# A linear attention layer and a gated feed-forward on eight cores: x' of the first window made on TensorE, the order of SP's loads at the join, and finer steps in the last tiles

## Chip, cores and metric

One Trainium2 chip, 8 cores, one element of the batch on each, no traffic between cores. The metric is the device time in microseconds (us) of the slowest core, as the median of several executions.

## What is computed

For each of the 8 batch elements, x is [4096, 1024] in f32, all weights are [1024, 1024]:

```python
q = softmax(x @ Wq, axis=-1)            # over the features
k = softmax(x @ Wk, axis=-2)            # over the 4096 tokens
v = x @ Wv
ctx = (k.T @ v) / 8                     # [1024, 1024]
y = (q @ ctx / 1024) @ Wo + bo
x = layernorm(x + y)
x_prev = shift x down by one token
xr = mu_r * x + (1 - mu_r) * x_prev;  xk = mu_k * x + (1 - mu_k) * x_prev
out = sigmoid(xr @ W_r.T) * (relu(xk @ W_k.T) ** 2 @ W_v.T)
x = layernorm(x + out)
```

The two layernorms have no scale and shift.

## The kernel before, in words

The kernel is written with one program for each engine and semaphores between them; each engine runs its list in order. The 4096 tokens are 8 windows of 512 (`NW`, w), a window is 4 tiles of 128 tokens (`NT`, t), and the 1024 features are 8 chunks of 128 (c, i, m). The host gives x in both layouts, `x` (tokens on the partitions) and `xT` (features on the partitions), in f32.

**Phase 1** works on G = softmax(k).T @ x, so that v is never made. Its steps are s = 8 w + c. `k_step` (L354) multiplies eight chunks of wk and xT into a bank of PSUM [128 features, 512 tokens]; VectorE's `k_max` keeps a running maximum over the tokens; ScalarE's `k_exp` makes exp in bf16 with its sum; TensorE transposes it back (`k_transpose`, L365); ScalarE evicts that (`k_evict`); four steps later (`LAG` = 4) `g_step` (L380) multiplies it with the plain x in bf16 (`xn`), and VectorE's `g_add` rescales and adds it into `g_acc`. TensorE's order in a step is g_step(s - 4), k_step(s), k_transpose(s - 1). At s = 32 the product P = Wv Wo is put in (`p_product`, L395).

Buffers that cast (f32 in HBM, bf16 in SBUF) are loaded by POOL's queue: `xt` (xT) and `xn` (x), two buffers each, and all weights. At the start POOL issues: a quarter of xT of window 0 (`load_first(0)`), wk's first piece, three quarters of xT, three pieces of wk, `xn` of window 0, four pieces of wk, xT of window 1; then the memsets and selects that make the identities `id_b` and `id_f`, then x of window 1. The later xT and x are released by the counts of finished k_steps and g_steps.

**The join.** G is scaled (`g_scale`, L626 on ScalarE and L790 on VectorE, count `gsa` and `gsv`), transposed (`g_transpose`, L412), evicted (`gt_evict`, L633 and L795, taking turns) and multiplied with P into M (`m_product`, L429), eight times; the halves are evicted by ScalarE (`m_evict`, L639) and VectorE (L800). Among these lie the first q window (`q_tile`, L462, `q_max`, `q_exp`, L649). exp(q) is transposed by DMA: SP's queue waits for exp of each tile and issues a DMA transpose to `qT` (`transpose_q`, L228). SP's list at the join is: the four transposes of window 0, wait for the scaling of G, x in f32 of windows 0 and 1 (`load_x`, L206, four DMAs each into `xw`), wait for the last `g_transpose`, x of window 2, transposes of window 1. VectorE's list in the loop over c = 0 to 7 has the adds of bo to these tiles:

```python
for c in range(8):
    if c in (2, 4, 6):
        gt_evict(c + 1)
    m_evict(c)
    if 3 <= c < 7:
        add_bo(0, c - 3)
    if c >= 4:
        add_bo(1, c - 4)
```

`add_bo` (L814) waits until all four tiles of its window are there.

**Phase 2** goes over the windows: u = exp(q) M (`u_tile`, L483), divided by the sum of exp and added to x in `xw` (L828), layernorm, transposes in f32 to features (L499), mixes with the shifted tokens, the three feed-forward products (L517, L536, L547), `z_tile` (L890, L895: two operations that gate and add), `z_stats` (L903 two half statistics, L908 their aggregate, L912 and L913 minus the mean and variance plus eps), for two tiles at a time GpSimd's power -0.5 (`rstd2`, L323) and product (L325), ScalarE's `out_apply` (L680) and SP's store of the tile (L213). In the last window this chain is what follows the last matmul.

Of the kernel before, what the change touches and what calls it, by code (L numbers as in the profile page):

```python
# [12 lines left out]
D = 1024  # L13
# [14 lines left out]
def build_nc():  # L28
# [51 lines left out]

    xw = [f32(f"xw{i}", [96, 112, 80][i], NT * D) for i in range(3)]
# [67 lines left out]
    l_first = [sem(f"l_first{i}") for i in range(4)]  # L149
# [19 lines left out]
    siv = sem("siv")  # L169
    pmm = sem("pmm"); pev = sem("pev")  # L170
# [14 lines left out]
    vb2 = sem("vb2"); va2 = sem("va2"); vv2 = sem("vv2"); gp2 = sem("gp2"); pw2 = sem("pw2"); oap = sem("oap")  # L185

# [16 lines left out]
    def sync_program(e):  # L203
# [28 lines left out]
        transpose_q(0)  # L232
# [3 lines left out]
        load_x(0)  # L236
        load_x(1)
# [11 lines left out]
        store(NW - 1)  # L249
        for i in range(3):  # L250
            e.wait_ge(sto[i], 64 * len(range(i, NW, 3)))


    def gpsimd_program(e):
# [9 lines left out]
        def load_wk(c):  # L264
            e.dma_start(out=wk[:, c * D:(c + 1) * D], in_=wk_h[:, c * D:(c + 1) * D]
                        ).then_inc(l_wk[c], 16)

        def load_first(i):
            e.dma_start(out=xt[0][:, 2 * i * T:2 * (i + 1) * T],
                        in_=xT_h[0][:, 2 * i * T:2 * (i + 1) * T]).then_inc(l_first[i], 16)  # L270

        load_first(0)
        load_wk(0)
        for i in range(1, 4):
            load_first(i)
        for c in range(1, 4):
            load_wk(c)
        load_xn(0)
        for c in range(4, 8):
            load_wk(c)  # L280
        load_xt(1)
# [7 lines left out]
                        channel_multiplier=1).then_inc(ini, 1)  # L289
        load_xn(1)  # L290
# [36 lines left out]

        load_xq(0)
# [4 lines left out]
        for w in range(NW):  # L333
            if 1 <= w < NW - 1:
                rstd1(w + 1)
            rstd2(w, 0)
            if w + 3 < NW:
                load_xq(w + 3)
            rstd2(w, 1)


    def tensor_program(e):
        def k_step(s):
            w, c = s // 8, s % 8
            if w == 0:
                e.wait_ge(l_wk[c], 16)
            elif c == 0:
                e.wait_ge(l_xt[w % 2], xt_loaded(w))
            if s >= 2:
                e.wait_ge(kex, s - 1)  # L350
            for i in range(8):
                if s == 0 and i % 2 == 0:
                    e.wait_ge(l_first[i // 2], 16)
                m = e.matmul(bank(s % 2), wk[:, c * D + 128 * i:c * D + 128 * (i + 1)],  # L354
                             xt[w % 2][:, i * T:(i + 1) * T], start=(i == 0), stop=(i == 7))
            m.then_inc(kmm, 1)

        def k_transpose(s):
            if s == 0:
                e.wait_ge(ini, 5)  # L360
            e.wait_ge(kex, s + 1)
            if s >= 2:
                e.wait_ge(tev, s - 1)
            for t in range(NT):
                m = e.transpose(bank_bf(2 + s % 2)[:, t * 128:(t + 1) * 128],  # L365
                                kx[s % 8][:, t * 128:(t + 1) * 128], id_b[:])
            m.then_inc(tmm, 1)

        def g_step(s):
            w, c = s // 8, s % 8  # L370
            if c == 0:
                e.wait_ge(l_xn[w % 2], 16 * (w // 2 + 1))
# [226 lines left out]
    def scalar_program(e):  # L599
        def k_exp(s):  # L600
# [144 lines left out]
        out_apply(NW - 1, 3)  # L745


    def vector_program(e):
        def k_max(s):
# [147 lines left out]
        def z_stats(w, t):  # L897

            for j in (2 * t, 2 * t + 1):
                if j == 0 and w >= 1:  # L900
                    e.wait_ge(va2, NT * w)
                e.wait_ge(zev, 8 * w + j + 1)
                e.bn_stats(bs2[:, 6 * j:6 * (j + 1)],  # L903
                           xw[w % 3][:, j * 512:(j + 1) * 512]).then_inc(vb2, 1)
# [4 lines left out]
            if t % 2:  # L909
                m, r = mv2[w % 2][:].rearrange("p (t s) -> p t s", s=2), slice(t - 1, t + 1)  # L910
# [3 lines left out]

        for s in range(NS + LAG):
            if s >= LAG:
# [22 lines left out]
        for c in range(8):  # L939
# [3 lines left out]
            if 3 <= c < 7:  # L943
                add_bo(0, c - 3)
# [23 lines left out]
        for w in range(NW):  # L968
# [102 lines left out]
```

## Time and profile before

| | us |
|---|---|
| median of 3 runs | 928.65 (928.19 to 929.04) |
| the profiled execution, its own time | 930.27 |
| its span, slowest core (core 5) | 928.7 |
| spans of the eight cores | 926.4 to 928.7 |
| TensorE busy in the span | 885.0 (95%) |
| VectorE, ScalarE, GpSimd busy | 597.5, 378.6, 49.5 |
| mean granted TensorE clock, core 5 | 0.993 |

The profile is one execution, recorded on core 5, the slowest; times in it run from the core's first instruction. A row of the timeline gives the start, how long the run of like instructions takes, engine, line, operation and tiles, their number, and in brackets how long the engine stood idle before it and what released it. PE is TensorE, DVE VectorE, ACT ScalarE, POOL GpSimd; SPq is SP's sequencer, which issues DMAs.

### The profile page before, as it was taken

To read this page: it belongs to the slowest core of one execution; us is meant where nothing else is said; L and a number is where in the kernel's file an instruction comes from. 1 tells how busy PE (TensorE), PEld (TensorE's weight loads), DVE (VectorE), ACT (ScalarE), POOL (GpSimd) and SP (SyncE) were. 2 spreads that over 40 slices of the span, in tenths; PEclk is the share of its full clock that TensorE was granted. 3 is DMA by queue.
4 is the path that set the end of the run, shared out by engine and by line. 5 is a ranking of instruction groups with operands and counts; after the bars stand their busy time and mean duration, and the time that the engine had idled before them with its cause. 6 is when DMAs were issued, how large, how long until landed. Compare 5 with 4: busy or idle time off the path is not lost.

```text
span 928.7 us, 13693 instructions; the slowest of 8 cores (926.4 to 928.7 us)
## 1 busy us (share of the span) xinstructions
PE 885.0 (95%) x4416; PEld 423.0 (46%) x4416; DVE 597.5 (64%) x1004; ACT 378.6 (41%) x825; POOL 49.5 (5%) x90
## 2 busy tenths in 40 slices
PE   3999999999999988999999999999999999989995
PEld 1444444444444433445445445445444444435442
DVE  0466640666665366677777767778768778786754
ACT  1344443444444302545516426335435444417443
POOL 3000000000000000000100100100000000000000
PEclk9999999999999999999999999999999999999998
DMA  9979997599501932200630450460270280022022
GB/s 126 157 112 157 152 155 118 74 143 148 85 8 35 236 94 41 50 1 2 144 128 1 90 183 1 63 210 1 41 232 1 25 217 32 15 32 91 1 91 91
DMA packets 51204, 83.19 MB, mean 90 GB/s; under 512 B 37568, under 2 KB 37568, under 8 KB 47424
## 3 DMA queue, kind: packets, MB, share of 16 engines
q0 software_dynamic: 5904, 39.85, 27.9%
q1 hardware_dynamic: 45232, 42.48, 16.0%
q8 instruction: 37, 0.61, 0.3%
q14 instruction: 31, 0.25, 0.1%
HBM read 97.00 MB, written 16.78 MB: 123 GB/s over the span
## 4 chain that ended last, share of the span: by engine, by line
PE 86%; DVE 4%; DMA 3%; issue 3%; POOL 1%; ACT 1%; SPq 1%; ACTq 0%; DVEq 0%; POOLq 0%
PE pd L517 12%; PE pd L380 12%; PE pd L462 12%; PE pd L483 11%; PE pd L354 11%; PE pd L547 10%; PE pd L536 10%; PE pd L395 3%; PE pd L499 3%; DMA xn<-x 2%; PE pd L365 1%; DVE xw L857 1%; DMA xw<-x 1%; PE pd L429 1%; POOL rs L317 1%
## 5 line engine op out<-in xcount | busy, mean ns | idle before, releaser
L354 PE MATMUL pd<-xt,wk_sb 128*128 128x512 bf16 x512 | 124.6, 386 | 14.5 <-DMA wk_sb<-wk 11.1
L380 PE MATMUL pd<-xn,kn 128*128 128x512 bf16 x512 | 120.8, 379 | 3.1 <-DMA xn<-x 1.5
L483 PE MATMUL pd<-m_sb,qT 128*128 128x512 bf16 x512 | 114.6, 383 | 7.4 <-ACT qn L649 3.4
L536 PE MATMUL pd<-wr_sb,xr 128*128 128x512 bf16 x512 | 121.0, 379 | 0.0
L547 PE MATMUL pd<-wv_sb,ka 128*128 128x512 bf16 x512 | 121.0, 379 | 0.0
L462 PE MATMUL pd<-wq_sb,xq 128*128 128x512 bf16 x512 | 112.3, 379 | 1.0 <-DVE xw L828 1.0
L517 PE MATMUL pd<-xk,wk_sb 128*128 128x512 bf16 x512 | 112.0, 379 | 0.0
L773 DVE SCALAR_TENSOR_TENSOR g_acc<-g_acc,al,pd 128x512 f32<-128x512 f32 x112 | 82.6, 746 | 40.4 <-PE pd L380 29.1
L698 ACT ACTIVATE th<-pd 128x512 f32<-128x512 f32 x64 | 38.4, 601 | 131.2 <-PE pd L536 131.2
L615 ACT ACTIVATE kn<-pd 128x512 bf16<-128x512 bf16 x64 | 38.2, 597 | 122.7 <-PE pd L365 122.7
L354 PEld LDWEIGHTS pd<-xt,wk_sb 128*128 128x128 bf16 x512 | 50.0, 99 | 77.7 <-issue 19.6
L483 PEld LDWEIGHTS pd<-m_sb,qT 128*128 128x128 bf16 x512 | 50.0, 98 | 68.4 <-issue 11.1
L649 ACT ACTIVATE qn<-pd,nmx 128x1024 bf16<-128x1024 f32 x32 | 35.7, 1114 | 103.7 <-DVE nmx L808 103.7
L547 PEld LDWEIGHTS pd<-wv_sb,ka 128*128 128x128 bf16 x512 | 50.1, 98 | 60.4 <-issue 0.4
L517 PEld LDWEIGHTS pd<-xk,wk_sb 128*128 128x128 bf16 x512 | 50.0, 98 | 60.5
L462 PEld LDWEIGHTS pd<-wq_sb,xq 128*128 128x128 bf16 x512 | 50.0, 98 | 59.6 <-issue 1.5
L536 PEld LDWEIGHTS pd<-wr_sb,xr 128*128 128x128 bf16 x512 | 50.1, 98 | 50.7
L756 DVE TENSOR_REDUCE nmt<-pd 128x1 f32<-128x512 f32 x56 | 38.7, 692 | 53.6 <-PE pd L354 53.6
L380 PEld LDWEIGHTS pd<-xn,kn 128*128 128x128 bf16 x512 | 47.3, 98 | 49.8 <-issue 4.2
L828 DVE SCALAR_TENSOR_TENSOR xw<-pd,rq,xw 128x512 f32<-128x512 f32 x64 | 47.6, 745 | 30.1 <-PE pd L483 29.8
L868 DVE SCALAR_TENSOR_TENSOR xr<-pd,mur_sb,hr 128x512 bf16<-128x512 f32 x64 | 48.0, 749 | 25.0 <-ACT hk L674 24.6
L890 DVE SCALAR_TENSOR_TENSOR th<-th,pd 128x512 f32<-128x512 f32 x64 | 43.8, 684 | 31.0 <-PE pd L547 30.9
(77 smaller groups left out, 931.8 us busy)
## 6 DMA issues: line engine op xcount, KB each, us to landing
xw<-x SPq DMA_DIRECT2D x32, 512.0 KB, 7.5
out<-xw SPq DMA_DIRECT2D x32, 512.0 KB, 3.1
xn<-x POOLq DMA_DIRECT2D x8, 1024.0 KB, 11.1
xq<-xT POOLq DMA_DIRECT2D x8, 1024.0 KB, 10.2
xt<-xT POOLq DMA_DIRECT2D x7, 1024.0 KB, 13.6
wk_sb<-wk POOLq DMA_DIRECT2D x8, 256.0 KB, 19.4
wavT_sb<-wavT POOLq DMA_DIRECT2D x1, 2048.0 KB, 23.9
wo_sb<-wo POOLq DMA_DIRECT2D x1, 2048.0 KB, 36.3
```

What stands on the lines that cost most here:

```text
L354: m = e.matmul(bank(s % 2), wk[:, c * D + 128 * i:c * D + 128 * (i + 1)], xt[w % 2][:, i * T:(i + 1) * T], start=(i == 0), stop=(i == 7))
L380: m = e.matmul(bank(4 + 2 * (s % 2) + h), kn[s % 8][:, t * 128:(t + 1) * 128], xn[w % 2][:, t * D + 512 * h:t * D + 512 * (h + 1)], start= ...
L462: m = e.matmul(bank(q_pair(t) + h), xq[:, i * T + 128 * t:i * T + 128 * (t + 1)], wq[:, i * D + 512 * h:i * D + 512 * (h + 1)], start=(i = ...
L483: m = e.matmul(bank(2 + h), qT[:, d * T + 128 * t:d * T + 128 * (t + 1)], m_sb[:, d * D + 512 * h:d * D + 512 * (h + 1)], start=(d == 0), ...
L517: i = e.matmul(bank(kf_bank(m)), wk2[:, k * D + 128 * m:k * D + 128 * (m + 1)], xk[:, k * T:(k + 1) * T], start=(k == 0), stop=(k == 7))
L536: m = e.matmul(bank(4 + j % 2), xr[w % 2][:, k * T + 128 * t:k * T + 128 * (t + 1)], wr[:, k * D + 512 * h:k * D + 512 * (h + 1)], start=( ...
L547: m = e.matmul(bank(6 + j % 2), ka[:, k * T + 128 * t:k * T + 128 * (t + 1)], wv2[:, k * D + 512 * h:k * D + 512 * (h + 1)], start=(k == 0 ...
L756: e.tensor_reduce(nmt[:, s % 2:s % 2 + 1], bank(s % 2), AX.X, ALU.max, negate=True).then_inc(vmx, 1)
L773: e.scalar_tensor_tensor(g, g, al[w % 2][:, c:c + 1], b, ALU.mult, ALU.add).then_inc(gac, 1)
L828: e.scalar_tensor_tensor(xs, bank(2 + h), rq[w % 2][:, t:t + 1], xs, ALU.mult, ALU.add).then_inc(uev, 1)
L868: e.scalar_tensor_tensor(xr[w % 2][:, c * T:(c + 1) * T], h, mur[:, c:c + 1], hr[c % 2][:, 0:T], ALU.mult, ALU.add)
L890: e.scalar_tensor_tensor(th[j % 4][:], th[j % 4][:], 1.0, bank(6 + j % 2), ALU.add, ALU.mult).then_inc(zt, 1)
```

## The change

- The first window's casting loads are gone, and wk's. SP loads x of window 0 and wk plain in f32 at the very start (`x_f`, four tiles; `wk_f`, eight pieces). TensorE transposes each tile of x in f32 into a pair of PSUM banks (`x_transpose`), ScalarE and VectorE evict two tiles each into `xt` in bf16, ScalarE casts x into `xn`, VectorE casts wk (`wk_cast`), two pieces ahead and one in each of the steps 1 to 6.
- POOL issues xT of window 1 only after wk's fifth piece has landed, behind its memsets and selects.
- At the join SP issues x of window 0 ahead of the transposes of exp(q), and the adds of bo of window 0 move up by one iteration.
- In the last window the statistics of a half tile are made right after its `z_tile`; the last two tiles have variances, power and apply each on its own, and the last tile is applied by VectorE in two halves, each with its store.

```diff
+    x_f = [f32(f"x_f{t}", 4 * t, D) for t in range(NT)]
+    wk_f = [f32(f"wk_f{c}", 48 + 4 * c, D) for c in range(8)]
...
         def store(w):
-            for t in range(NT):
+            for t in range(NT if w < NW - 1 else NT - 1):
...
+        for t in range(NT):
+            e.dma_start(out=x_f[t][:], in_=x_h[0][:, t * D:(t + 1) * D]).then_inc(l_x0[t], 16)
+        for c in range(8):
+            e.dma_start(out=wk_f[c][:], in_=wk_h[:, c * D:(c + 1) * D]).then_inc(l_wk[c], 16)
...
-        transpose_q(0)
 
         e.wait_ge(gsa, 4)
         e.wait_ge(gsv, 4)
         load_x(0)
+        transpose_q(0)
         load_x(1)
...
         store(NW - 1)
+        for h in range(2):
+            e.wait_ge(olast, h + 1)
+            e.dma_start(out=out_h[N - 128:N, 512 * h:512 * (h + 1)],
+                        in_=xw[(NW - 1) % 3][:, 3 * D + 512 * h:3 * D + 512 * (h + 1)]
+                        ).then_inc(sto[(NW - 1) % 3], 16)
...
-        load_first(0)
-        load_wk(0)
-        for i in range(1, 4):
-            load_first(i)
-        for c in range(1, 4):
-            load_wk(c)
-        load_xn(0)
-        for c in range(4, 8):
-            load_wk(c)
-        load_xt(1)
         e.memset(id_b[:], 1.0).then_inc(ini, 1)
...
+        e.wait_ge(l_wk[4], 16)
+        load_xt(1)
         load_xn(1)
...
+        def rstd2_last():
+
+            w = NW - 1
+            for t in (2, 3):
+                n = 2 * w + t
+                e.wait_ge(vv2, n)
+                e.tensor_tensor(rs2[w % 2][:, t:t + 1], ve2[w % 2][:, t:t + 1], mhalf[:, t:t + 1],
+                                ALU.pow).then_inc(gp2, 1)
+                if t == 2:
+                    e.wait_ge(gp2, n)
+                    e.tensor_tensor(nmr2[w % 2][:, t:t + 1], nm2[w % 2][:, t:t + 1],
+                                    rs2[w % 2][:, t:t + 1], ALU.mult).then_inc(pw2, 1)
...
+        def x_transpose(t):
+
+            if t == 0:
+                e.wait_ge(ini, 5)
+            e.wait_ge(l_x0[t], 16)
+            for i in range(8):
+                m = e.transpose(pair(2 * t)[:, i * 128:(i + 1) * 128],
+                                x_f[t][:, i * 128:(i + 1) * 128], id_f[:])
+            m.then_inc(ftm, 1)
+
         def k_step(s):
             w, c = s // 8, s % 8
             if w == 0:
-                e.wait_ge(l_wk[c], 16)
+                e.wait_ge(cwk, c + 1)
...
+            if s == 0:
+                e.wait_ge(fta, 2)
+                e.wait_ge(ftv, 2)
...
+        for t in range(NT):
+            x_transpose(t)
         for s in range(NS + LAG):
...
+        x_cast(0)
+        x_evict(1)
+        x_cast(1)
+        x_evict(3)
+        x_cast(2)
+        x_cast(3)
         for s in range(NS + 1):
...
         out_apply(NW - 1, 2)
-        out_apply(NW - 1, 3)
...
+        def last_apply():
+            w, t = NW - 1, NT - 1
+            e.wait_ge(gp2, 2 * w + 3)
+            for h in range(2):
+                xs = xw[w % 3][:, t * D + 512 * h:t * D + 512 * (h + 1)]
+                e.tensor_scalar(xs, xs, mv2[w % 2][:, 2 * t:2 * t + 1], rs2[w % 2][:, t:t + 1],
+                                ALU.subtract, ALU.mult).then_inc(olast, 1)
+
+        x_evict(0)
+        x_evict(2)
+        wk_cast(0)
+        wk_cast(1)
         for s in range(NS + LAG):
+            if 1 <= s < 7:
+                wk_cast(s + 1)
...
-            if 3 <= c < 7:
-                add_bo(0, c - 3)
+            if 2 <= c < 6:
+                add_bo(0, c - 2)
...
                 for j in range(2, 8):
                     z_tile(w, j)
+                    z_bn(w, j)
                     if j % 2:
-                        z_stats(w, j // 2)
+                        z_aggr(w, j // 2)
+                last_apply()
                 continue
```

`z_bn` is the half-tile statistics and `z_aggr` the rest of the former `z_stats`; in the last window `z_aggr` makes minus the mean and the variance for tiles 2 and 3 one by one.

## Rows read from the trace of the kernel before

**Rows 1.** Waits of TensorE over the span: engine, line, awaited: us in total, times, longest.

```profile
PE pd L429 <- DVE gt L795: 4.0, 2, 2.1
```

**Rows 2.** Timeline of TensorE, start of phase 1.

```profile
16.25 1.01 PE L354 MATMUL pd<-xt,wk_sb 128*128 128x512 bf16 x2 [1.15 <-DMA xt<-xT]
18.57 3.34 PE L354 MATMUL pd<-xt,wk_sb 128*128 128x512 bf16 x8 [1.31 <-DMA wk_sb<-wk]
21.75 0.39 PE L365 MATMUL pd<-id_b,kx 128*128 128x128 bf16 x4
...
27.70 1.89 PE L380 MATMUL pd<-xn,kn 128*128 128x512 bf16 x8 [1.53 <-DMA xn<-x]
...
31.37 1.89 PE L380 MATMUL pd<-xn,kn 128*128 128x512 bf16 x8
```

**Rows 3.** Timeline of ScalarE, its first instructions.

```profile
18.15 1.28 ACT L605 ACT_TABLE_LOAD   x1 [18.15 <-DVE nm L753]
19.45 0.69 ACT L605 ACTIVATE kx<-pd,nm 128x512 bf16<-128x512 f32 x1
```

**Rows 4.** Stretches: length, engines' busy us (count), granted clock, DMA share, GB/s.

```profile
5.00:10.00 5.00, 0.25 (x1) 0.14 (x2) 0.00 (x0) 0.00 (x0) 4.86 (x13) 1.00 1.00 118
10.00:15.00 5.00, 2.69 (x6) 0.27 (x4) 0.00 (x0) 0.00 (x0) 0.77 (x2) 1.00 1.09 144
```

**Rows 5.** Timelines of VectorE, ScalarE, TensorE at the join: scaling of G, transposes in f32.

```profile
286.38 0.75 DVE L790 TENSOR_SCALAR gs<-g_acc,sinv 128x1024 bf16<-128x1024 f32 x1
...
291.59 1.14 ACT L626 ACTIVATE gs<-g_acc,sinv 128x1024 bf16<-128x1024 f32 x1
...
369.00 0.63 PE L499 MATMUL pd<-id_f,xw 128*128 128x128 f32 x4 [1.60 <-DVE xk L870]
```

**Rows 6.** Instructions on tile xw: count, duration ns min/median/max, starts.

```profile
L857 DVE TENSOR_SCALAR xw<-xw,mv,rs x32: 804/807/814, 357.4 to 844.0; 128x1024 f32<-128x1024 f32 x32
```

**Rows 7.** Line L256, xT of windows 1 to 7: issue to landing.

```profile
DMA to landing us min/median/max: 11.0/13.6/32.0
```

**Rows 8.** Timelines of SP, VectorE and TensorE at the join, in order of time.

```profile
304.81 23.65 SPq L206 DMA_DIRECT2D xw<-x  x12
...
315.75 3.62 PE L429 MATMUL pd<-p_sb,gt 128*128 128x512 bf16 x16
...
319.67 1.23 DVE L814 TENSOR_TENSOR xw<-xw,bo_b 128x1024 f32<-128x1024 f32 x1 [3.41 <-DMA xw<-x]
...
321.75 3.61 PE L429 MATMUL pd<-p_sb,gt 128*128 128x512 bf16 x16 [1.94 <-DVE gt L795]
...
326.39 1.23 DVE L814 TENSOR_TENSOR xw<-xw,bo_b 128x1024 f32<-128x1024 f32 x1 [3.17 <-DMA xw<-x]
...
330.40 0.68 DVE L795 COPY gt<-pd 128x1024 bf16<-128x1024 bf16 x1
...
331.33 5.30 PE L429 MATMUL pd<-p_sb,gt 128*128 128x512 bf16 x16 [2.08 <-DVE gt L795]
...
337.58 13.97 PE L483 MATMUL pd<-m_sb,qT 128*128 128x512 bf16 x64 [0.94 <-DVE m_sb L800]
```

**Rows 9.** Stretch at the last product of the join, columns as in rows 4.

```profile
333.00:338.00 5.00, 4.06 (x13) 1.43 (x12) 2.21 (x3) 0.60 (x1) 0.00 (x0) 0.74 0.48 195
```

**Rows 10.** Timelines of VectorE, GpSimd, ScalarE and SP after the last matmul.

```profile
918.54 0.69 DVE L890 SCALAR_TENSOR_TENSOR th<-th,pd 128x512 f32<-128x512 f32 x1 [1.97 <-PE pd L547]
919.33 0.69 DVE L895 SCALAR_TENSOR_TENSOR xw<-th,xw 128x512 f32<-128x512 f32 x1
919.94 1.28 DVE L903 BATCH_NORM_STATS2 bs<-xw 128x6 f32<-128x512 f32 x2
...
922.02 0.70 POOL L323 TENSOR_TENSOR rs<-ve,mhalf 128x2 f32<-128x2 f32 x1 [12.30 <-DVE ve L913]
...
923.15 2.37 ACT L680 ACTIVATE xw<-xw,nmr,rs 128x1024 f32<-128x1024 f32 x2 [5.70 <-POOL nmr L325]
...
924.46 1.46 SPq L213 DMA_DIRECT2D out<-xw  x2
```

More of the change, by code:

```diff
@@ L148, in build_nc @@
     l_xt = [sem("l_xt0"), sem("l_xt1")]
-    l_first = [sem(f"l_first{i}") for i in range(4)]
+    l_x0 = [sem(f"l_x0{t}") for t in range(NT)]
     l_wk = [sem(f"l_wkc{i}") for i in range(8)]
@@ L169, in build_nc @@
     siv = sem("siv")
+    ftm = sem("ftm")
+    fta = sem("fta"); ftv = sem("ftv")
+    cxn = sem("cxn")
+    cwk = sem("cwk")
     pmm = sem("pmm"); pev = sem("pev")
@@ L185, in build_nc @@
     vb2 = sem("vb2"); va2 = sem("va2"); vv2 = sem("vv2"); gp2 = sem("gp2"); pw2 = sem("pw2"); oap = sem("oap")
+    olast = sem("olast")
     def xt_loaded(w):
@@ L249, in sync_program @@
         store(NW - 1)
+        for h in range(2):
[3 more added lines that the diff above has]
+                        ).then_inc(sto[(NW - 1) % 3], 16)
         for i in range(3):
-            e.wait_ge(sto[i], 64 * len(range(i, NW, 3)))
+            last = 16 if i == (NW - 1) % 3 else 0
+            e.wait_ge(sto[i], 64 * len(range(i, NW, 3)) + last)
     def gpsimd_program(e):
@@ L338, in gpsimd_program @@
                 load_xq(w + 3)
-            rstd2(w, 1)
+            if w < NW - 1:
+                rstd2(w, 1)
+        rstd2_last()
     def tensor_program(e):
+        def x_transpose(t):
[6 more added lines that the diff above has]
+            m.then_inc(ftm, 1)
         def k_step(s):
@@ L350, in k_step @@
                 e.wait_ge(kex, s - 1)
+            if s == 0:
+                e.wait_ge(fta, 2)
+                e.wait_ge(ftv, 2)
             for i in range(8):
-                if s == 0 and i % 2 == 0:
-                    e.wait_ge(l_first[i // 2], 16)
                 m = e.matmul(bank(s % 2), wk[:, c * D + 128 * i:c * D + 128 * (i + 1)],
@@ L358, in k_transpose @@
         def k_transpose(s):
-            if s == 0:
-                e.wait_ge(ini, 5)
             e.wait_ge(kex, s + 1)
@@ L370, in g_step @@
             w, c = s // 8, s % 8
-            if c == 0:
-                e.wait_ge(l_xn[w % 2], 16 * (w // 2 + 1))
+            if s == 0:
+                e.wait_ge(cxn, NT)
+            elif c == 0:
+                e.wait_ge(l_xn[w % 2], 16 * (w // 2 + w % 2))
             e.wait_ge(tev, s + 1)
@@ L599, in scalar_program, with x_evict, x_cast @@
     def scalar_program(e):
+        def x_evict(t):
+            e.wait_ge(ftm, t + 1)
+            e.activation(xt[0][:].rearrange("p (i n) -> p i n", i=8)[:, :, 128 * t:128 * (t + 1)],
+                         pair(2 * t).rearrange("p (i n) -> p i n", i=8), ACT.Copy, bias=0.0,
+                         scale=1.0).then_inc(fta, 1)
+        def x_cast(t):
+            e.wait_ge(l_x0[t], 16)
+            e.activation(xn[0][:, t * D:(t + 1) * D], x_f[t][:], ACT.Copy, bias=0.0,
+                         scale=1.0).then_inc(cxn, 1)
         def k_exp(s):
@@ L744, in scalar_program, with x_evict, wk_cast @@
         out_apply(NW - 1, 2)
-        out_apply(NW - 1, 3)
     def vector_program(e):
+        def x_evict(t):
+            e.wait_ge(ftm, t + 1)
+            e.tensor_copy(xt[0][:].rearrange("p (i n) -> p i n", i=8)[:, :, 128 * t:128 * (t + 1)],
+                          pair(2 * t).rearrange("p (i n) -> p i n", i=8)).then_inc(ftv, 1)
+        def wk_cast(c):
+            e.wait_ge(l_wk[c], 16)
+            e.tensor_copy(wk[:, c * D:(c + 1) * D], wk_f[c][:]).then_inc(cwk, 1)
         def k_max(s):
@@ L895, in z_tile, with z_bn, z_aggr @@
             e.scalar_tensor_tensor(xs, th[j % 4][:], 0.5, xs, ALU.mult, ALU.add).then_inc(zev, 1)
[L897 to L904, printed above, removed]
+        def z_bn(w, j):
+            if j == 0 and w >= 1:
+                e.wait_ge(va2, NT * w)
+            e.wait_ge(zev, 8 * w + j + 1)
+            e.bn_stats(bs2[:, 6 * j:6 * (j + 1)],
+                       xw[w % 3][:, j * 512:(j + 1) * 512]).then_inc(vb2, 1)
+        def z_aggr(w, t):
             if t == 0 and w >= 2:
@@ L908, in z_stats @@
             e.bn_aggr(mv2[w % 2][:, 2 * t:2 * t + 2], bs2[:, 12 * t:12 * t + 12]).then_inc(va2, 1)
-            if t % 2:
-                m, r = mv2[w % 2][:].rearrange("p (t s) -> p t s", s=2), slice(t - 1, t + 1)
+            single = w == NW - 1 and t >= 2
+            if t % 2 or single:
+                m, r = mv2[w % 2][:].rearrange("p (t s) -> p t s", s=2), slice(t if single else t - 1, t + 1)
                 e.wait_ge(va2, NT * w + t + 1)
@@ L913, in z_stats @@
                 e.tensor_scalar(ve2[w % 2][:, r], m[:, r, 1], EPS, None, ALU.add).then_inc(vv2, 1)
+        def z_stats(w, t):
+            z_bn(w, 2 * t)
+            z_bn(w, 2 * t + 1)
+            z_aggr(w, t)
+        def last_apply():
[9 more added lines that the diff above has]
+        wk_cast(1)
         for s in range(NS + LAG):
+            if 1 <= s < 7:
+                wk_cast(s + 1)
             if s >= LAG:
```

6 lines of the change are left out of this document (removed).

## The prediction

> **What bounds the kernel now.** I read the page first (TensorE is busy for all but some 44 us of the span), then the waits of TensorE, the timeline of its first 30 us, and the timelines around the join of the two phases and around the end. In the steady part nothing waits: one step of phase 1 starts 3.67 us after the other (27.70 and 31.37 [rows 2]). So the time is the steady stream plus what TensorE loses at three places, and the change touches just these.
>
> Start: the eight matmuls of the first step are broken up by four arrivals of xT; the last two begin at 16.25 [rows 2]. The next eight take 3.34 us, 0.43 each, where later ones take 0.216 (1.73 us for eight, as the starts show): TensorE at 1.2 instead of 2.4 GHz [rows 2], although the column of the granted clock reads 1.00 at the start [rows 4]. The first product of G begins at 27.70, after 1.53 us of waiting for the plain copy of x [rows 2].
>
> Join: x of window 0 is issued behind four DMA transposes, at 304.81, and VectorE stands in the first add of bo for it until 319.67 [rows 8]. Two evictions that TensorE waits for are queued behind such an add: 4.0 us in two waits [rows 1]. The product after the second wait takes 5.30 us instead of 3.62, in a stretch with a mean granted clock of 0.74 [rows 8, 9].
>
> End: after the last matmul a chain of some ten microseconds runs through VectorE, GpSimd, ScalarE and the store [rows 10].
>
> **Part 1, the start.** Removed: 13 casting loads of POOL (1 MB of bf16 for xT, 2 MB for wk, 1 MB for x, each read as twice that). Added: 12 plain loads on SP's queue, 0.5 MB each; four go ahead of wk. Bytes read before the first step can be complete fall little (2.6 MB, as before), but the plain copy of x no longer costs a load: 2.1 MB fewer are read before the first product of G. The rate: in before 118 GB/s land from 5 to 10 us and 144 from 10 to 15, in bf16, so 236 and 288 read [rows 4]. I take 300 for plain loads and keep 236 as the slow bound. Loads start to move 1.4 us after their issue; issued by SP at 1.6, the four tiles of x (2.1 MB) take 7.0 us from 3.0: the last is there at 10.0, wk's first piece at 11.8, and every further one 1.75 later.
>
> TensorE's transposes of a tile: eight of the kind that now runs four to a group in f32; a group takes 0.63 us [rows 5], so two take some 1.1, or 1.9 at the low clock. The last group ends at 11.9. ScalarE's eviction of it, 128x1024 from f32 to bf16, is nearest to its scaling row of 1.14 us [rows 5]: 13.1. VectorE's cast of wk is nearest to its 0.75 us row of the same shape [rows 5]: 12.6, hidden. First step at 13.2. Its eight matmuls I cost at the low clock (3.4 us, as the row at 18.57), since nothing ahead of it fills TensorE: 16.6. From the step's end to ScalarE's start were 0.9 us (16.25 + 1.01 to 18.15 [rows 2, 3]), exp and its accumulator read are 0.9 [rows 3]: 18.4; the second step, of which I take half at the low clock, ends about 19.0, and the first transpose of K follows. (All of it low: 20.0, and the part gives 3.3.) From there to the first product of G before needed 27.70 - 1.53 - 21.75 = 4.4 us [rows 2]. So 19.0 + 4.4 = 23.4, against 27.70: **4.3 us** gained.
>
> The bounds. With both steps at full clock the transpose of K comes at 16.9 and G at 21.3: gain 6.4. With loads at 236 GB/s x is there at 11.9, the first step at 15.1, and wk's third and fourth pieces, whose casts now stand in VectorE's order ahead of the next maximum, at 18.6 and 20.8; G starts at about 25.8: gain 1.9. ScalarE's table load of 1.28 us stands just ahead of the first exp now [rows 3]; as Copy runs first in the new order I put the load there, where nothing waits. If a second one came before exp it would cost up to 1.3. ScalarE's four casts of x (4 x 1.14) end at 15.4, ahead of the first exp, and are hidden; later than 18 they would push it. VectorE's six other casts add 0.75 us to steps of 3.67 us in which it has over 1.5 us free: hidden. xT of window 1 is now issued only after wk's fifth piece, at about 19, and x of window 1 behind it; needed four steps of 3.67 and one product of 1.73 after that of G: 23.4 + 16.4 = 39.8. Its row lands in 13.6 in the median, 11.0 to 32.0 [rows 7]: about 33, hidden by 7 us.
>
> On the queue, a rule against the change: the Trainium skill (DMA: Bandwidth & Descriptors, Issuing engines are not separate DMA queues) says that loads issued by SP and by POOL share the same engines, so moving them to SP buys issue time and no bandwidth; by it alone the part would give what the slow bound gives. The trace of before has no plain load at its start to show it. On the table: the Trainium skill (ScalarE: Activation LUTs, Table sets) says that copy is in every set, and its section on the cost of a load adds 1.38 us of draining to the 1.28, an estimate of 2.7 for a switch. The row agrees on 1.28 [rows 3]; were the set loaded for Copy not the one with exp, exp would end at 21.1 and the part give 2.2.
>
> **Part 2, the join.** x of window 0 (4 DMA issues) moves in SP's queue ahead of the four transposes of q. It waits only for the scaling of G, whose last piece on ScalarE ends at 292.73 [rows 5], so it is issued at 292.8, 12 us earlier. Its 2.1 MB take 7.0 us at 300 GB/s, and some 3 more beside the transposes; it lands by about 303, 8 us ahead of the first add of bo, which moves up by one iteration (c = 2, about 312). The transposes go later by at most the load; they are needed only by the first product with M, at 331 at the earliest, over 20 us on. x of window 1 is issued at 304.8, where x of window 0 was, so it lands at 319.6 at the latest. The first add that reads it comes at c = 4: VectorE reaches it at 321.3 (the product of 315.75 is that of c = 4 [rows 8], 3.45 long with its eviction from 319.5: 0.6, and one add of 1.2). Margin 1.7 us.
>
> Without the waits: the products start at 315.75, 319.65, 323.55, 327.0. VectorE before the last: eviction at 323.4, two adds 2.3, eviction of the transpose 0.7, hand-over 0.25: 327.2. A wait of 0.2 remains. The last product then ends at 330.8 and the first with M starts 0.95 later, at 331.75, against 337.58 [rows 8]: **5.8 us**. This holds the 4.0 of waits, less 0.2, and 1.7 to 2 of low clock. Bounds: 3.0, if x of window 1 comes 3 us after its need and a wait and part of the low clock return; 5.9 at the top. Everything behind keeps its distance to TensorE, so I shift it unchanged.
>
> **Part 3, the end.** Now statistics run tile by half tile, so one of the two at 919.94 is gone from the chain; the last one must wait for its sum: 919.33 + 0.79 (the distance at which the sum follows the product, 918.54 to 919.33) = 920.12, where before the second ran from 920.55. Gain 0.43. The power in GpSimd works on one column: its row is 0.70 for two [rows 10]; I take 0.53, an estimate between that and nothing saved. The second GpSimd operation and ScalarE's two applies (2.37 us) leave the chain. Worked out: the last statistics end at 920.8; from there to GpSimd's start before needed 0.8 (921.22 to 922.02 [rows 10]), so 921.6 to 922.1; VectorE's two half applies from 922.25, at half of the 0.807 us row each [rows 6]: 922.7 and 923.05. The last store is issued at 923.1 instead of 925.6 (the last of the two in rows 10, which start at 924.46), and is half as large. The end was 3.1 us after the issue; two halves with all 512 KB counted from the first one give 922.8 + 3.1 = 925.9 against 928.7: **2.8 us**. Bounds: 2.4 (each small store with a latency of its own) and 3.2.
>
> **Sum.** 4.3 + 5.8 + 2.8 = 12.9. The profiled execution took 930.27 (span 928.7 and 1.6 around it), so it would take 917.4; the median of the runs shown is 928.65, 1.6 less, so it becomes 915.75, say **915.8**. All other instructions are the same. A change under 0.2% (1.9 us) can't be told from none.
>
> **Rivals.** (a) The first loads run at the slow bound, 236 GB/s: 1.9 + 5.8 + 2.8 = 10.5, 918.2. For it: that is the rate that the first 10 us of before show, on all cores at once [rows 4]. Against it: plain loads in the join land two tiles in some 15 us beside other transfers. 25 in 100.
> (b) x of window 1 comes late at c = 4, as its load starts behind the last transpose exactly as before; the margin is 1.7 us. 4.3 + 3.0 + 2.8 = 10.1, 918.6. 10 in 100.
> (c) The full clock from the first step on: 6.4 + 5.8 + 2.8 = 15.0, 913.7. For it: TensorE transposes from 5 us on, with short gaps; against it, four groups of 1.1 us leave it idle for a third of the time. 12 in 100.
> (d) Slower: the first loads run at the slow bound, and xT of window 1, whose issue now hangs on them, comes late. wk's fifth piece lands at 3.0 + 4.7 MB at 236 GB/s = 23; the load issued then shares the engines with three pieces of wk and the next x, and with its longest row, 32.0 [rows 7], lands at 55, where the step that reads it is due at 25.8 + 16.4 = 42.2. The stall of 12.8 and a low clock behind it (1.7, as in rows 2 for eight matmuls) stand against the 10.5 of (a): 4.0 lost, 932.6. It decides from a landing of some 28 us on. Against it: only one load of seven can be that longest row, and the median is 13.6. 3 in 100.
> (e) The start gives nothing, as evictions, casts and maxima, all on two engines, take what the loads gain: 5.8 + 2.8 = 8.6, 920.0. 7 in 100.
> The forecast itself, all three parts with the start between 3 and 5.5: 43 in 100.
>
> **The numbers.** The forecast's own range is 914 to 917.5. With (a), (b) and (c) it covers some 89 in 100; the 8 in 10 reach from 913.3 to 919.2. Faster by over 0.2%: all but (d) and small unforeseen losses, 0.95; within 0.2%: 0.02; slower: 0.03.
>
> **What would show it.** First step of phase 1 at 13.2 (12.9 to 15.1); its eight matmuls 1.7 or 3.4 us; first product of G at 23.4 where it was 27.70; one table load, ahead of the first cast; no wait for xT of window 1. At the join no wait of TensorE on VectorE above 0.3 us, no stretch under 1.00 there, and the first product with M 16.0 us after the product of c = 4 begins (331.75 - 315.75), where it was 21.8. At the end 7.4 us from the last gating product's start to the end of the span, where it is 10.2. Wrong would make it: loads of plain x far slower than 236 GB/s, a late xT of window 1, or a stall later in phase 2 that the earlier loads bring.

## The result, and the profile after

The changed kernel is slower: 938.69 us in the median (936.14 to 940.86), against 928.65; the ratio is 1.0107, with a 95% interval of 1.0065 to 1.0148. Forecast were 915.8 us and 0.986. Some executions of any kernel here are slow at a low granted clock on one die, and all medians and ratios of this document leave them out (with them the two medians are 939.78 and 928.85).

The first view is the list of the cores' spans. Before they lay within 2.3 us; now they lie 20 us apart, and the shortest is near the forecast:

```profile
core 0: 936.5 us, clock 0.983
core 1: 919.3 us, clock 0.991
core 2: 932.8 us, clock 0.987
...
core 4: 918.8 us, clock 0.995
core 5: 938.9 us, clock 0.982
core 6: 918.9 us, clock 0.995
```

In the next execution it was core 1 that took 936.6 us and core 5 918.9. All cores run the same program on loads of the same size, so something happens by chance, often enough that in each of the three executions at least one of eight has it. For each core I cut the span at two events, the first product of G (G0) and the first product with M (M0):

| us | G0 | M0 - G0 | end - M0 | span |
|---|---|---|---|---|
| before, core 5 (slowest) | 27.70 | 309.88 | 591.12 | 928.7 |
| before, all cores | 26.30 to 27.70, mean 27.01 | 307.99 to 309.88 | 591.06 to 591.78 | 926.4 to 928.7 |
| forecast | 23.4 | 304.05 | 588.3 | 915.8 |
| after, core 5 (slowest) | 25.79 | 323.99 | 589.12 | 938.9 |
| after, core 4 | 24.60 | 304.04 | 590.16 | 918.8 |
| after, all cores | 23.78 to 26.14, mean 25.02 | 304.03 to 323.99 | 589.03 to 591.57 | 918.8 to 938.9 |

So the loss is in the join, and only on some of the cores: M0 - G0 is 304.03 to 304.05 on three, 307.9 and 310.5 on two, and 319 to 324 on three. SP's timeline for core 5, the whole join and then a closer window:

```profile
290.94 2.69 SPq L214 DMA_DIRECT2D xw<-x  x4
293.73 35.17 SPq L240 DMA_TRANSPOSE qT<-qn  x4
328.95 4.14 SPq L214 DMA_DIRECT2D xw<-x  x8
```

```profile
301.45 18.08 SPq L240 DMA_TRANSPOSE qT<-qn  x1
```

The third transpose keeps SP's sequencer for 18.08 us; in the steady part one takes 1.22. x of window 1 stands behind it and is issued at 328.95, where x of window 0 was issued at 304.81 before [rows 8]. On core 4 of the same execution the four take 15.28:

```profile
289.76 1.77 SPq L214 DMA_DIRECT2D xw<-x  x4
291.62 15.28 SPq L240 DMA_TRANSPOSE qT<-qn  x4
306.96 15.48 SPq L214 DMA_DIRECT2D xw<-x  x8
```

Who waits for it is in VectorE's and TensorE's timelines of core 5 (start, length, line, tiles, wait before it):

```profile
337.26 1.22 DVE L869 TENSOR_TENSOR xw<-xw,bo_b 128x1024 f32<-128x1024 f32 x1 [17.88 <-DMA xw<-x]
...
342.38 6.46 PE L457 MATMUL pd<-p_sb,gt 128*128 128x512 bf16 x16 [17.13 <-DVE gt L850]
349.78 13.97 PE L511 MATMUL pd<-m_sb,qT 128*128 128x512 bf16 x64 [0.94 <-DVE m_sb L855]
```

It is the same chain as in [rows 8], add of bo, eviction of the transpose, product, but with 17.1 us where there were 1.9 and 2.1, and with the last product at half speed behind it (6.46 us for sixteen matmuls).

What the DMA engines did meanwhile, in stretches of core 5 (columns as in [rows 4]: the last two are the engines' busy share and GB/s):

```profile
295.00:300.00 5.00, 5.00 (x25) 2.29 (x24) 2.33 (x3) 1.39 (x3) 0.53 (x1) 1.00 0.96 306
300.00:305.00 5.00, 5.00 (x31) 2.53 (x30) 1.01 (x2) 3.13 (x5) 0.00 (x0) 1.00 2.02 168
305.00:310.00 5.00, 5.00 (x37) 2.76 (x36) 1.53 (x3) 0.60 (x1) 0.00 (x0) 1.00 0.75 56
...
315.00:320.00 5.00, 5.00 (x31) 2.52 (x30) 2.90 (x4) 1.90 (x3) 0.00 (x0) 1.00 1.08 51
```

From 305 to 325 their busy share is 0.75 to 1.37 and they move 48 to 56 GB/s. x of window 0 has landed by 301.5, so only two kinds of transfer are left in them: the transposes, and POOL's casting load of xT for q window 1 (xq). DMA issues from 290 to 345 us, median time to landing, on core 5 and then on core 4:

```profile
xq<-xT POOLq DMA_DIRECT2D x1, 1024.0 KB, 30.1
qT<-qn SPq DMA_TRANSPOSE x4, 22.7
```

```profile
xq<-xT POOLq DMA_DIRECT2D x1, 1024.0 KB, 9.3
qT<-qn SPq DMA_TRANSPOSE x4, 9.5
```

I call this state the crawl. The start, by TensorE's timeline of core 5 and one line of VectorE's, answers to [rows 2]:

```profile
5.05 1.94 PE L366 MATMUL pd<-id_f,x_f 128*128 128x128 f32 x8 [5.05 <-DMA x_f<-x]
...
12.38 1.67 PE L366 MATMUL pd<-id_f,x_f 128*128 128x128 f32 x8 [0.16 <-DMA x_f<-x]
15.29 0.69 DVE L802 CAST wk_sb<-wk_f 128x1024 bf16<-128x1024 f32 x1 [1.73 <-DMA wk_f<-wk]
16.38 5.30 PE L382 MATMUL pd<-xt,wk_sb 128*128 128x512 bf16 x16 [2.32 <-DVE wk_sb L802]
...
25.79 1.89 PE L408 MATMUL pd<-xn,kn 128*128 128x512 bf16 x8
```

And the end, VectorE, GpSimd and SP of core 5, to [rows 10]:

```profile
931.28 0.69 DVE L945 SCALAR_TENSOR_TENSOR th<-th,pd 128x512 f32<-128x512 f32 x1 [1.17 <-PE pd L575]
...
934.34 0.55 POOL L336 TENSOR_TENSOR rs<-ve,mhalf 128x1 f32<-128x1 f32 x1 [6.02 <-DVE ve L970]
935.00 1.00 DVE L982 TENSOR_SCALAR xw<-xw,mv,rs 128x512 f32<-128x512 f32 x2 [0.81 <-POOL rs L336]
935.62 0.81 SPq L264 DMA_DIRECT2D out<-xw  x2
```

From the last gating product to the end 7.6 us (931.28 to 938.9), where it was 10.2.

### The profile page after: what moved, and what is told of

It is laid out like the page before. It is cut to its first block, busy times and chain, and to the rows that moved or that the text cites. A ratio compares the mean times of both kernels' runs of the same rounds, so it can differ in the third digit from the quotient of the medians.

```text
span 938.9 us, 13799 instructions; the slowest of 8 cores (918.8 to 938.9 us)
## 1 busy us (share of the span) xinstructions
PE 891.2 (95%) x4448; PEld 430.0 (46%) x4448; DVE 606.3 (65%) x1018; ACT 382.9 (41%) x830; POOL 42.6 (5%) x78
## 4 chain that ended last, share of the span: by engine, by line
PE 85%; DVE 4%; SPq 4%; issue 2%; DMA 2%; ACT 1%; POOL 1%; DVEq 0%; POOLq 0%; ACTq 0%
PE pd L382 12%; PE pd L545 12%; PE pd L408 11%; PE pd L511 11%; PE pd L490 10%; PE pd L575 10%; PE pd L564 10%; SPq L240 4%; PE pd L423 3%; PE pd L527 3%; PE pd L391 2%; DMA wk_f<-wk 1%; DVE xw L912 1%; DMA xw<-x 1%; PE pd L457 1%
## 5 line engine op out<-in xcount | busy, mean ns | idle before, releaser
L382 PE MATMUL pd<-xt,wk_sb 128*128 128x512 bf16 x512 | 122.5, 383 | 2.3 <-DVE wk_sb L802 2.3
```

## The experiments

Theories. **T1**: the transposes are held up in SP's own queue by the x loads ahead of them. **T2**: transposes that run beside the casting load crawl, and x ahead of them only pushes them into it. **T3**: any load beside a transpose does it. **T4** came after the first four runs: it takes x loads, transposes and the casting load in flight together. In the table, "before" is the kernel before on the same chip in the same rounds, and "SP" is the time from the start of the first of the four transposes of window 0 to the end of the last instruction of them on SP, over the eight cores of the profiled execution.

| kernel | median us | before | ratio (95%) | SP, us | cores above 20 |
|---|---|---|---|---|---|
| before | 928.65 | | | 12.6 to 12.9 | 0 |
| changed | 938.69 | 928.65 | 1.0107 (1.0065 to 1.0148) | 15.3 to 35.2 | 5 |
| join undone | 927.22 | 930.18 | 0.9968 (0.9955 to 0.9981) | 12.6 to 13.0 | 0 |
| join alone | 941.91 | 931.70 | 1.0116 (1.0092 to 1.0140) | 15.2 to 32.5 | 4 |
| start alone | 929.78 | 931.70 | 0.9988 (0.9973 to 1.0002) | 12.6 to 12.9 | 0 |
| end alone | 927.62 | 930.32 | 0.9971 (0.9959 to 0.9983) | 12.6 to 12.9 | 0 |
| xq held for transposes | 923.46 | 930.18 | 0.9929 (0.9914 to 0.9944) | 9.5 to 11.5 | 0 |
| x of window 0 by POOL | 950.83 | 930.18 | 1.0223 (1.0208 to 1.0238) | 11.3 to 43.2 | 4 |
| the same, xq held | 923.29 | 930.32 | 0.9917 (0.9901 to 0.9934) | 11.8 to 13.2 | 0 |
| transposes wait for x | 926.28 | 930.18 | 0.9947 (0.9926 to 0.9968) | 10.0 to 12.0 | 0 |
| before, late transposes | 936.32 | 930.32 | 1.0057 (1.0042 to 1.0072) | 9.0 to 11.7 | 0 |
| x of window 1 by POOL | 923.48 | 931.70 | 0.9919 (0.9898 to 0.9940) | 11.1 to 22.7 | 3 |
| xq held for x of window 1 | 923.44 | 930.32 | 0.9918 (0.9903 to 0.9933) | 9.5 to 11.5 | 0 |
| the same, adds spread | 921.18 | 931.70 | 0.9897 (0.9876 to 0.9918) | 9.5 to 11.0 | 0 |

**The join undone.**

```diff
+        transpose_q(0)
         e.wait_ge(gsa, 4)
         e.wait_ge(gsv, 4)
         load_x(0)
-        transpose_q(0)
         load_x(1)
...
-            if 2 <= c < 6:
-                add_bo(0, c - 2)
+            if 3 <= c < 7:
+                add_bo(0, c - 3)
```

> The changed kernel with the join undone: SP issues the four transposes of exp(q) first and x of window 0 behind them, and the adds of bo stand where they stood. All theories put the loss into the join, so this should be faster than before: the first product of G started at 23.8 to 26.1 on the eight cores instead of 27.7 (1.6 to 3.9 us), and the end gave 2.6: 922.4 to 924.6, and spans that differ by some 3 us between cores, not 20. If the loss sits elsewhere (first loads, last tiles), it stays above 930.

Measured 927.22: start and end together give 0.32%, the spans lie 918.9 to 925.4. The loss is gone, but the time is 2.6 us above the expected range; the run with the start alone shows the low clock that has a part in that.

**The join alone**, in the kernel before: the reverse of this edit.

> The kernel before with the join's edits alone: x of window 0 ahead of the transposes in SP's queue, the adds of bo one iteration up. If the loss sits in the join alone, several cores show transposes of 15 to 35 us and the time is 940 to 950, above the changed kernel by what start and end give (4 to 7 us). If the start's shift of 2 us is needed for the collision with the casting load of xT, it is 924 to 927.

Measured 941.91. The start's shift isn't needed: four cores crawl. SP's timeline of core 6, the worst:

```profile
292.22 2.86 SPq L206 DMA_DIRECT2D xw<-x  x4
295.19 32.48 SPq L228 DMA_TRANSPOSE qT<-qn  x4
327.72 4.87 SPq L206 DMA_DIRECT2D xw<-x  x8
```

M0 - G0 is 304.04 to 304.54 on the four quick cores and 319.3 to 321.8 on the others, nothing between.

**The casting load held** until the four transposes have landed, in the changed kernel:

```diff
             else:
                 e.wait_ge(qmm, NT * w)
+            if w == 1:
+                for t in range(NT):
+                    e.wait_ge(qtr[t], 16)
             e.dma_start(out=xq[:], in_=xT_h[w]).then_inc(l_xq, 16)
```

> The changed kernel, with POOL's load of xT for q window 1 (1 MB of bf16, cast from f32) held until the four transposes of window 0 have landed. Theory T1 (the transposes are held up in SP's own queue by the x loads ahead of them): no change, 936 to 940, transposes still 13 to 35 us. Theory T2 (transposes that run beside the casting load of xT crawl, and x ahead of them only pushes them into it): the four end by about 306, x of window 1 is issued at 306, no wait of TensorE above 1 us, 916 to 919. Theory T3 (any load beside a transpose makes it crawl): the first two stay slow, the last two are quick; 917 to 925.

Measured 923.46, and no core above 11.5 us on SP. T1 falls: SP's order is unchanged, and x's loads still stand ahead of the transposes. The four are even quicker on SP than before, by core 0:

```profile
289.17 1.77 SPq L214 DMA_DIRECT2D xw<-x  x4
291.04 11.36 SPq L240 DMA_TRANSPOSE qT<-qn  x4
302.45 19.40 SPq L214 DMA_DIRECT2D xw<-x  x8
```

The time is 4 us above T2's range and inside T3's: waits of 0.6 to 1.7 us stay on four cores, and the rest is in phase 2 (below). What T3 says of the single transposes is seen as well: the first two, beside x's loads, land 7.7 to 10.0 and 5.4 to 6.8 us after their issue, the last two after 3.1 to 5.1. That is slower than the 3.1 of the first ones before, but no crawl.

**x of window 0 by POOL**, at the same time, so that it is not in SP's queue:

```diff
-        load_x(0)
         transpose_q(0)
         load_x(1)
...
         load_xq(0)
+        e.wait_ge(gsa, 4)
+        e.wait_ge(gsv, 4)
+        for t in range(NT):
+            e.dma_start(out=xw[0][:, t * D:(t + 1) * D],
+                        in_=x_h[0][:, t * D:(t + 1) * D]).then_inc(l_xp, 16)
         load_xq(1)
```

> The changed kernel, with x of window 0 issued by POOL at the same time (after the scaling of G), so that SP's queue holds only the four transposes and then x of window 1; xT for q window 1 follows in POOL's queue behind x. T1 (order within SP's queue): transposes as before, 12.9 us for the four on SP, x of window 1 issued at about 303, 917 to 919. T2 and T3 (a load of any queue beside the transposes): as slow as the changed kernel or slower, 930 to 940, since both loads now lie beside the last two transposes.

Measured 950.83, the slowest of all. T1 falls a second time: with nothing of x ahead of them on SP, the transposes crawl for longer. Core 5:

```profile
291.91 43.21 SPq L241 DMA_TRANSPOSE qT<-qn  x4
335.17 4.14 SPq L215 DMA_DIRECT2D xw<-x  x8
```

Three of the eight cores show 11.3 to 11.6 us and one 19.7, so here, too, the state is there on some cores only.

**The same, with the casting load held.**

> As the kernel with x of window 0 on POOL's queue, but with the casting load of xT for q window 1 held until the four transposes have landed, so that only plain loads lie beside transposes. T2 (the casting load does it): no slow transposes on any core, 917 to 921. T3 (any load beside transposes does it): the first two transposes lie beside POOL's plain load, several cores show them at 20 us and more, 930 to 945. In between would be T3 with a price by the number of transfers in flight.

Measured 923.29, 11.8 to 13.2 us on SP on all cores. Plain loads beside transposes, even of POOL's queue, leave the time on SP where it was before (12.6 to 12.9), though a single transpose lands up to 11.2 us after its issue. So T3 falls as the cause of the crawl.

**The transposes wait for x of window 0** (one line, `e.wait_ge(l_xw[0], 64)`, ahead of them in the changed kernel).

> The changed kernel, with SP waiting until x of window 0 has landed before it issues the first transpose (at about 299). T1: the four transposes take some 6 us from then on, x of window 1 is issued at about 306, 917 to 920. T2: all four now lie beside the casting load of xT (issued at 298, 9 to 10 us long): at least as slow as the changed kernel, 935 to 942. T3: as T2.

Measured 926.28, with 10.0 to 12.0 us on SP and no crawl. But the overlap is not the planned one. The casting load is issued at 297.9 to 300.2 and lands 8.5 to 10.8 us later; the first two transposes lie beside it, the third is issued about as it lands and the fourth behind it. POOL's and SP's timelines of core 5, where it lands at 308.62:

```profile
298.42 0.53 POOL L316 DMA_DIRECT2D xq<-xT  x1 [52.34 <-PE pd L491]
300.69 11.41 SPq L240 DMA_TRANSPOSE qT<-qn  x4
```

```profile
308.53 3.57 SPq L240 DMA_TRANSPOSE qT<-qn  x2
```

So T2 falls only in part: two transposes issued behind a casting load don't crawl with it. What this order costs is the late issue of x of window 1 (309.5 to 315.0), with waits of up to 4.4 us.

**Late transposes**, in the kernel before: all four of window 0 wait for the last exp.

```diff
-                e.wait_ge(qex, NT * w + t + 1)
+                e.wait_ge(qex, NT * (w + 1) if w == 0 else NT * w + t + 1)
```

> The kernel before, with one change: the four transposes of window 0 all wait for the last exp of the window (at about 303), so that they run back to back beside the casting load of xT (issued at 300.9), with no x load ahead of them. If transposes beside a casting load suffice for the collapse (T2), cores with 20 us and more appear and the time is 935 to 945, for x comes later still. If it takes x loads in the queues as well (T4), the four take 10 to 12 us on SP, x of window 0 is issued at about 309 instead of 304.8 to 314, and the time is 931 to 934, 2 to 5 us above before from the later x.

Measured 936.32, 2 us above the range, but by the wait that was named: 9.0 to 11.7 us on SP, x of window 0 issued at 310.3 to 314.8, and TensorE waits 3.8 to 8.4 us for VectorE. No crawl. This and the run before say the same of the pair, and both of the same pair: here, too, the third transpose is issued only 0.1 us before the casting load lands (309.70 and 309.78 on core 5). T4 agrees with both, but they don't show it.

**x of window 1 by POOL**, plain, at the time of the casting load, which follows when all has landed.

> The changed kernel, in which POOL issues x of window 1 as four plain loads at the time at which it issued the casting load of xT (at about 298), beside the transposes and behind SP's loads of x of window 0; the casting load follows when all has landed. Same three partners in flight as in the changed kernel, but none of them casts. If it takes a cast for the collapse, the transposes stay under 14 us on SP and the time is 921 to 924. If any load of POOL's queue that joins SP's loads and transposes does it, several cores show 20 us and more, and the time is 930 to 945.

Inconclusive between the two, and the bar that I had set for the time was a wrong one: nothing waits behind the transposes here any more, so the time (923.48) can't show them. By the transposes themselves three cores show 21.2 to 22.7 us, the other five 11.1 to 16.5. Core 6:

```profile
290.84 2.59 SPq L215 DMA_DIRECT2D xw<-x  x4
293.53 22.59 SPq L241 DMA_TRANSPOSE qT<-qn  x4
```

That is slower than the pairs, with 2.1 MB of plain data as the third partner, and milder than with the cast, where up to 43.2 were seen. So a third partner that doesn't cast slows them too; whether the cast makes the full crawl, or the amount, stays open.

**The end alone.**

> The kernel before with the finer steps in the last tiles alone. From the last gating product's start to the end of the span 7.6 us instead of 10.2: 2.6 us faster, 927.6 against 930.2 of before on this chip.

Measured 927.62 against 930.32: 2.7 us, where 2.6 was expected; the chain on core 4 is 7.5 us (918.59 to 926.1).

**The start alone.**

> The kernel before with the start's edits alone (plain first loads, casts and transposes of x on chip). The first product of G at 23.8 to 26.5 where it is 26.3 to 27.7, so 1.9 us faster in the mean of the cores: 928 to 929 against 930.3. If a low clock behind the 2.7 us wait near 820 us falls on the slowest core, 2.4 us of it go: 929 to 931.

Measured 929.78: 1.9 us in the medians, 0.12% in the ratio, no difference that can be told. G0 is at 23.98 to 26.82, mean 25.45, 1.6 earlier. What is lost again: on four cores the stretch from 820 to 830 us has a mean granted clock of 0.83 or 0.84, and end - M0 is 592.9 to 594.3 there against 591.3 to 592.7 on the others.

**xq held for x of window 1**, with two waits in POOL's queue ahead of it (the four transposes, then `l_xw[1]` at 64).

> The changed kernel, with the casting load of xT for q window 1 held until the transposes of window 0 and x of window 1 have landed (it is needed only after the first products with M, at some 343). Holding it until the transposes alone gave 923.5 with waits of 0.6 to 1.7 us left on four cores, as x of window 1 shared its way with xT. This should take those away: 921.5 to 923, a wait of 0.3 us at most. If xT then comes too late for q window 1 a wait of TensorE for it shows at 343.

Measured 923.44 (923.35 to 923.53). All waits of the join are gone: M0 - G0 is 304.04 on all eight cores, to 0.01 us; SP on core 6:

```profile
290.94 2.70 SPq L214 DMA_DIRECT2D xw<-x  x4
293.74 10.77 SPq L240 DMA_TRANSPOSE qT<-qn  x4
304.56 19.96 SPq L214 DMA_DIRECT2D xw<-x  x8
```

What is left is behind M0: 588.7 to 589.2 on six cores, 591.2 and 591.5 on two. TensorE of core 5, one of the two, and the stretch around it:

```profile
817.73 11.86 PE L515 MATMUL pd<-m_sb,qT 128*128 128x512 bf16 x48 [2.70 <-DVE xw L887]
```

```profile
810.00:830.00 20.00, 17.30 (x75) 7.39 (x74) 15.22 (x26) 1.90 (x4) 2.03 (x2) 0.91 0.07 13
```

The 48 matmuls behind a wait of 2.70 us take 11.86 us, 1.3 more than the 10.52 that they take on the six other cores. The wait is old (2.7 us before as well); VectorE stands in four adds of bo to the last window ahead of the first u.

**The adds spread**: of these four, two move to the end of window 5's statistics.

```diff
-                for t in range(NT):
+                for t in range(2, NT):
                     add_bo(w + 1, t)
                 kf_square(w, range(2))
...
                     q_max(w + 2, t)
                 z_stats(w, t)
+                if w == NW - 3 and t >= 2:
+                    add_bo(NW - 1, t - 2)
```

> The changed kernel with the casting load of xT held until x of window 1 has landed, and one thing more: two of the four adds of bo to the last window move from the front of window 6's work on VectorE to the end of window 5's. In the kernel with the hold alone the cores differ only in the first loads and in a low clock behind the 2.7 us wait near 820 us (end less first product with M: 589.1 on six cores, 591.2 and 591.5 on two). Theory: the wait shrinks by the two adds (2.3 us) to some 0.4, and no core falls to the low clock behind it: 589.1 becomes 586.8, on all cores; time 919.5 to 921 against 923.4. Rival: the adds are in the way of the statistics that they now stand among, and push the maxima of q; then the wait reappears at 801 to 815 and nothing is gained.

Measured 921.18 against 931.70, ratio 0.9897: 1.0% below the kernel before and the quickest here, though its interval overlaps those of the kernels with xq held. The clock is as the theory has it, no core falls below 0.99 behind the wait (core 5, the row that answers to the one above):

```profile
816.10 10.52 PE L515 MATMUL pd<-m_sb,qT 128*128 128x512 bf16 x48 [1.87 <-DVE xw L887]
```

The size is not: the wait shrank by 0.8 us, not by 2.3; that the adds push VectorE's work at the end of window 5 would explain it and was not tested. End - M0 is 587.8 to 588.1 on four cores and 589.0 to 589.4 on the others, and here the difference lies elsewhere: from 320 to 400 us the mean granted clock is 0.98 on the first four and 0.96 on the others.

## Why the prediction was wrong, point by point

**The failing step** is in part 2: "The transposes go later by at most the load", and "x of window 1 is issued at 304.8, where x of window 0 was, so it lands at 319.6 at the latest". It was issued at 307.0 to 329.0. I costed the transposes as work that is late and needed late, with 20 us of cover, and that is true of their results; but their issue occupies SP's sequencer, and x of window 1, with 1.7 us of margin, is behind it. And I took their length to stay as in the view of before, where each starts into idle engines: three of the four land 3.1 us after their issue, and only the last, at 10.0, lies beside a load for its whole length. In the changed kernel, with x's loads and the casting load around them, the four keep SP 15 to 35 us. The other runs show the same step from the other side: with the casting load out of the overlap and behind x of window 1, M0 - G0 is 304.04 on all eight cores, where the forecast worked out 304.05. So the chain of the join, its beat and its 5.8 us were right, for a machine without the crawl.

**The start** gave less: G0 at 25.79 on the slowest core against 23.4, a gain of 1.9 for 4.3. The term that was mis-sized is the rate of the loads. The last tile of x is transposed from 12.38, as it lands, where the forecast had it at 10.0. The first step starts at 16.38, not 13.2, and what it waits for last is another thing than in the forecast, which had wk's cast hidden behind the evictions: it is wk's cast, and that waits for wk's first piece until 15.29, where 11.8 was forecast. That 1.9 is the value of rival (a) is in part luck: (a) had the first step at 15.1, so it came 1.3 later, and from there to G0 it took 9.4 us where (a) has 10.7. Up to 15 us the engines moved some 3.4 MB by the stretches of core 5 (28, 297, 147 and 338 GB/s in the first four of 2.5 us, 279 in the next 5), 228 GB/s in the mean; 2.6 MB of it were needed. The low clock of the first steps was foreseen: 5.30 us for sixteen matmuls. The rate did not rise with the change of queue and of kind: 243 GB/s from 5 to 10 us and 279 from 10 to 15, where 236 and 288 were read before. The trace so agrees with the rule of the Trainium skill that the prediction named, in DMA: Bandwidth & Descriptors, Issuing engines are not separate DMA queues. One table load, at 4.98, ahead of the first cast; no wait for xT of window 1; both as predicted.

**The end** gave 2.6 where 2.8 was forecast, GpSimd's one-column power took 0.55 for the 0.53 estimated.

**"Everything behind keeps its distance to TensorE, so I shift it unchanged"** was the second wrong step. End - M0 has up to 2.5 us more on some cores (591.6 against 589.0), most of it by a low clock behind the 2.7 us wait, where the 48 matmuls take 11.95 to 12.21 us on five cores and 10.52 on three. It isn't the doing of the change's edits to the start and the join, for with the end alone, where nothing ahead of 820 us is changed, four of eight cores have it, and in the profiled execution of before none. In the profiled executions of five kernels (join undone, start alone, end alone, xq held in both ways) the slowest core has it; in that of the changed kernel the slowest has not. It is a term that the maximum over eight cores often takes and that one profile of before did not show.

**The rivals.** (b) named the place, the late x of window 1 at c = 4, and got its cause and size wrong: "a wait and part of the low clock", 3 us, where it was up to 17.1 and 2.8. (d), the slower one, looked at a casting load that comes late because it shares the engines, at the start, where no run showed it; in the join that happened to another load, and backwards: it was the casting load that made others late. The chances named for the range add up to 90 in 100, not 89. The chance of slower, 0.03, rested on no rival in which the transposes get longer by their neighbours.

**What stays open** is why three partners are too many and two are not, and what decides it on a core. The crawl comes with x's loads, transposes and the casting load in flight at once (5, 4 and 4 of eight cores in three kernels), and in no kernel with only two of the three, unless the 21.2 to 22.7 us of three cores with 2.1 MB more of plain loads is a mild form of it. In it, transposes and casting load share all 16 engines at 50 GB/s. Whether fewer bytes ahead, or a casting load in pieces, would do was not tried.

A rival to T4 stands untested: the order. In all three crawling kernels two or three transposes are under way when the casting load is issued, and the others join it; in the two runs of the pair at most one is, and only two lie beside it but for the last 0.2 us. So what is missing in the pair may be x's loads, or transposes already under way, or a third transpose. For a part of x's loads the traces have an order, not a proof: how long after the issue of the casting load the last tile of x of window 0 lands sorts the cores of each of the three kernels into quick and slow. In the changed kernel it is 1.2 to 1.8 us on the three cores with 15.3 to 16.1 us on SP, and 2.0 to 2.7 on the five above 20; in the join alone 0.3 to 1.5 on the quick four and 2.8 to 3.0 on the slow four; with x of window 0 by POOL 2.1 to 2.9 on the quick three, 3.3 on the one with 19.7 us, and 4.0 to 10.2 on the slow four. A tile can also be late by the same crowding, so this doesn't say which comes first.

The Trainium skill (DMA: Bandwidth & Descriptors, Rules for kernel authors) asks for transposes of different queues to be put one behind the other, as they corrupt each other's data, and says that a transpose next to ordinary DMAs needs nothing. That is a rule on right data, and it is not one on time: here four transposes keep SP up to 43.2 us next to ordinary DMAs, and 9.0 to 13.2 next to either kind of load alone.

## What to carry to other kernels

A transfer that moves up in a queue changes who is in flight together: list for each what else runs in its new window, on every queue, and whether the trace of before has that company at all; where it hasn't, the durations of before are no price for it. What is queued behind an instruction waits for its issue to end, not for its result to be needed. And with eight cores under one maximum, look at all of them: a term that strikes some core in every execution is in every time.

## What the runs showed of the hardware that was not expected

- Four DMA transposes of 128x1024 in bf16 keep SP 12.6 to 12.9 us before (with waits for exp), 9.5 to 13.2 beside plain loads, 9.0 to 12.0 where a casting load lies beside the first two, and 11.3 to 43.2 beside both, by core; where they take over 20, the casting load of 1 MB lands 15.8 to 38.6 us after its issue in place of 9.2 to 11.7.
- A wait of TensorE of 2.70 us at one fixed place is followed by 48 matmuls in 10.52 us on some cores and in 11.86 to 12.21 on others; behind one of 1.87 at the same place they take 10.52 on all eight.
